# Two-layer graph network: one-hots of the second layer made half an iteration ahead, rows of the first layer scaled by ScalarE

### Which function is being tuned?

```python
x = _layernorm(x + _L0_gnn_ref(x, fc_w, attn_w, src, dst))
x = _layernorm(x + _L1_gnn_ref(x, stack([src, dst]), edge_attr_32, msg_w, msg_b, self_w, self_b))

# L0: z = h @ fc_w.T;  e = leaky_relu(es[src] + ed[dst]);  w = exp(e - max of e over the edges of dst)
#     h_out[dst] += w / sum(w) * z[src]
# L1: messages = concat([x[src], edge_attr], 1) @ msg_w + msg_b
#     out = x @ self_w + self_b + (sum of messages per dst) / max(deg, 1)
```

### What was edited?

In the second layer (VectorE):

- The second one-hots have 8 buffers in place of 4. The pairs for tiles 0 to 7 of the next iteration are made in the second half of the current one, those for tiles 8 to 15 in the first half, and additions stand between them. Before, all 16 pairs were made in the first half.
- The additions of the gathered tiles are spread over every second step, those of the counted tiles over steps 20 to 31 and the first five steps of the next iteration. Before, they came in runs of 4 and of 16.
- The first ranks are loaded into registers in seven groups for an iteration, before in five. TensorE takes the gathered batches at steps 2, 10, 18 and 26, before at 7, 15, 23 and 31, and transposes the node rows at step 12 in place of 4.

In the first layer ScalarE scales the rows of a batch with four activations, one batch ahead of TensorE's sum, where VectorE did it with one multiplication. `HY` and `OH` move into `rank_rows_t`, which makes room for the buffers.

```diff
-    NBUF = 4
+    NBUF = 8
@@ first layer, VectorE, weigh(b, i, sl)
-                v.tensor_tensor(SR[:, sl, :, 0:D], Gt[:, bass.ds((b % 2) * BT + q0, QT), :],
-                                WD[:, bass.ds(q0, QT), 0:1].to_broadcast([P, QT, D]), ALU.mult).then_inc(rows_scaled, 1)
@@ first layer, TensorE, sum_batch
+                t.wait_ge(rows_scaled, n + 1 + 2 * BB)
@@ first layer, ScalarE
+            def scale_rows(b, i, sl):
+                n = b * BB + i
+                alone(a, agg, n + 1)
+                for j in range(QT):
+                    k = bass.ds(i * QT + j, 1)
+                    w = a.activation(SR[:, sl, j:j + 1, 0:D], Gt[:, bass.ds((b % 2) * BT + i * QT + j, 1), :], ACT.Copy,
+                                     scale=WD[:, k, 0:1].rearrange("p t o -> p (t o)"))
+                w.then_inc(rows_scaled, 1)
+            def choose_and_sum(b, i, sl, last):
+                onehot_of_hi(b + 1, i, sl)
+                if not last:
+                    scale_rows(b, i + 1, 1 - sl)
+                evacuate(MPb[sl], CS, b * BB + i, mp_free)
@@ second layer, VectorE, additions and one-hots
             def add1(n, r, w, bank):
-                v.wait_ge(acc_add, n + 1)
+                v.wait_ge(acc_add, n + 2 * GT)
                 a = acc[0:D, bass.ds(r, w)]
                 v.tensor_tensor(a, bank, a, ALU.add).then_inc(acc_add, 1)
+            def count_onehots1(i, u, s):
+                v.wait_ge(counted, i * 32 + u + 1)
+                v.tensor_scalar(OHl[:, u, :], iotak[:, 0:P], lst[:, s, GT + u:GT + u + 1], None, ALU.is_equal)
+                k = u % NBUF
+                if u >= NBUF:
+                    v.wait_ge(counted, i * 32 + u + 1 + GT - NBUF)
+                v.tensor_scalar(OHk[:, k:NBUF + u + 1:NBUF + u - k, :],
+                                iotak[:, :].rearrange("p (n k) -> p n k", n=2), lst[:, s, u:u + 1], None,
+                                ALU.is_equal).then_inc(oh_made, 1)
+            def rest_of1(i, s, u, r_b, r_k):
+                n = i * 32 + (0, 2, 3, 5, 6)[u]
+                if u % 2 == 0:
+                    add_batch1(3, u // 2 + 1, r_b[u // 2], n)
+                    n = n + 1
+                add_kept1(KEPT + u, r_k[u], n)
+            KEPT = 11
+            BUILDS = {1: 8, 3: 9, 4: 10, 6: 11, 7: 12, 9: 13, 10: 14, 12: 15, 17: 0, 19: 1, 21: 2, 23: 3, 25: 4, 27: 5, 29: 6, 31: 7}
@@ second layer, VectorE, one iteration
-            def iteration1(i, loaded, s):
-                before = (s - 1) % SL
-                n0 = i * 32
-                alone(v, list_in[s], loaded)
-                for u in range(2 * GT):
-                    if u % 8 == 1:
-                        onehots1(i * QT + u // 8, s, u // 8)
-                    for first, q, done, at, n in ((8, 3, i * QT, before, 0), (16, 0, i * QT + 1, s, 4),
-                                                  (20, 1, i * QT + 2, s, 8), (28, 2, i * QT + 3, s, 28)):
-                        if u == first:
-                            alone(v, agg1, done + 2 * QT)
-                            r = ranks1(at, GT + q * QT, QT)
-                        if first <= u < first + QT:
-                            add_batch1(q, [r[u - first]], n0 + n + u - first, [u - first])
-                    if u == 24:
-                        alone(v, y_p, i + 1)
-                        r = ranks1(before, 0, GT)
-                        add_kept1(r, n0 + 3 * QT, range(GT))
-                    ...
-                    if u < GT:
-                        (the two one-hots of tile u, as count_onehots1 has them)
+            def iteration1(i, next_loaded, s):
+                after, before, before2 = (s + 1) % SL, (s - 1) % SL, (s - 2) % SL
+                n = i * 32 + 8
+                for u in range(2 * GT):
+                    if u == 0:
+                        r3, rk = ranks1(before, GT + 3 * QT + 1, QT - 1), ranks1(before2, KEPT, GT - KEPT)
+                    if u < GT - KEPT:
+                        rest_of1(i, s, u, r3, rk)
+                    if u == 6:
+                        alone(v, acc_add, i * 32 + 8 + 2 * GT)
+                        v.sem_inc(list_free, 1)
+                    for q, first in ((0, 6), (1, 14), (2, 22), (3, 30)):
+                        if u == first:
+                            alone(v, agg1, i * QT + q + 1 + 2 * QT)
+                            r = ranks1(s, GT + q * QT, QT if q < 3 else 1)
+                        if first <= u < first + 2 * QT and u % 2 == 0:
+                            add_batch1(q, (u - first) // 2, r[(u - first) // 2], n)
+                            n = n + 1
+                    if u == 15:
+                        self_in(i)
+                    if u == 17:
+                        alone(v, list_in[after], next_loaded)
+                    if u in BUILDS:
+                        count_onehots1(i if u < GT else i + 1, BUILDS[u], s if u < GT else after)
+                    if u in (4, 12, 20):
+                        onehots1(i * QT + u // 8 + 1, s, u // 8 + 1)
+                    if u == 20:
+                        rk = ranks1(before, 0, KEPT)
+                        alone(v, y_p, i + 1)
+                        self_out(i)
+                    if u > 20:
+                        add_kept1(u - 21, rk[u - 21], n)
+                        n = n + 1
+                    if u == 28:
+                        onehots1((i + 1) * QT, after, 0)
@@ second layer, TensorE, one iteration
-                    if u == 4:
+                    if u == 12:
                         alone(t, list_free, i + 3)
                         self_in(i)
-                    if u % 8 == 7:
-                        batch1(i, s, u // 8, QT, arrived, i * 32 + 4 * (u // 8) + 1)
+                    if u % 8 == 2:
+                        batch1(i, s, u // 8, QT, arrived, i * 32 + (27, 39, 44, 48)[u // 8])
```

More of the change, by code:

```diff
@@ L85, in gnn_layers @@
     assert NR * P == E and RC % CG == 0 and NP * NJ == N and D == 64
-    assert BB % 2 == 0 and NB % 2 == 0 and NHI % 2 == 0 and DI % UN == 0 and UN % SL == 0 and (NBUF + GT) * HH * W <= 2 * (NB * BB + NT) and NL == NB - 3 and RC - DI <= GI - DI
+    assert BB % 2 == 0 and NB % 2 == 0 and NHI % 2 == 0 and DI % UN == 0 and UN % SL == 0 and (NBUF + GT) * HH * W <= 2 * (NB * BB + NT + 2 * WIN) and NL == NB - 3 and RC - DI <= GI - DI
     assert NCG % 2 == 0 and N - 1 + WIN < ACCW and BT - LASTQ < GT
@@ L119, in gnn_layers @@
         idxg = sb("idxg", [P, 2, BT], I32)
-        rank_rows_t = sb("rank_rows_t", [P, NB * BB + NT], I32)
+        rank_rows_t = sb("rank_rows_t", [P, NB * BB + NT + 2 * WIN], I32)
         prev_i = sb("prev_i", [BT, NB], I32)
@@ L158, in gnn_layers @@
         WD = sb("WD", [P, BT, 2])
-        HY = sb("HY", [NHI, 2, WIN], BF16)
         L0 = sb("L0", [P, 2 * QT * CS + QT * (P + D) + 5 * P + 2 * BT])
-        OH = sb("OH", [NHI, 2, WIN], BF16)
         nhi = sb("nhi", [P, 1])
@@ L212, in gnn_layers @@
         OHk = rank_rows_t[:, 0:(NBUF + GT) * HH * W // 2].bitcast(BF16).rearrange("p (n k) -> p n k", n=NBUF + GT)
+        HY, OH = [rank_rows_t[0:NHI, NB * BB + NT + k * WIN:NB * BB + NT + (k + 1) * WIN].bitcast(BF16)
+                  .rearrange("h (s r) -> h s r", s=2) for k in range(2)]
         G = place(0, P, 2 * BT * D)
@@ L696, in _ @@
                                   (mp_free, 2), (hb_used, 2), (onehot_hi, 2), (ed_ready, 2), (list_st, 16),
-                                  (lo_r, 2), (list_free, SL - 1), (counted, GT), (evicted, 4), (summed, 1),
-                                  (sum_out, 1), (sum_t, 1), (acc_add, 1), (y_r, 1),
+                                  (lo_r, 2), (list_free, SL - 2), (counted, GT), (evicted, 4), (summed, 1),
+                                  (sum_out, 1), (sum_t, 1), (acc_add, 2 * GT), (y_r, 1),
                                   *[(s, 2) for s in rk_p + rows_r + node_p], *[(s, 6) for s in centred]):
@@ L1179, in add1, with add_batch1, add_kept1 @@
             def add1(n, r, w, bank):
-                v.wait_ge(acc_add, n + 1)
+                v.wait_ge(acc_add, n + 2 * GT)
                 a = acc[0:D, bass.ds(r, w)]
                 v.tensor_tensor(a, bank, a, ALU.add).then_inc(acc_add, 1)
[L1187 to L1193, removed]
+            def add_batch1(q, j, r, n):
+                add1(n, r, P, GBK[q % 2][:, j * P:(j + 1) * P])
+            def add_kept1(t, r, n):
+                add1(n, r, W, TB[:, t * W:(t + 1) * W])
             def self_in(c):
@@ L1200, in self_out @@
                 v.tensor_tensor(xv[:, bass.ds(c, 1), :], YB.unsqueeze(1), xv[:, bass.ds(c, 1), :], ALU.add).then_inc(y_r, 1)
-            def iteration1(i, loaded, s):
-                before = (s - 1) % SL
-                n0 = i * 32
-                alone(v, list_in[s], loaded)
-                for u in range(2 * GT):
-                    if u % 8 == 1:
-                        onehots1(i * QT + u // 8, s, u // 8)
-                    for first, q, done, at, n in ((8, 3, i * QT, before, 0), (16, 0, i * QT + 1, s, 4),
```

(65 more changed lines are left out.)

### Where does the old version spend its time?

How to read it: one execution, slowest core, us unless ns; L and a number is a source line. 1 busy time by engine, 2 the same in 40 slices (tenths; PEclk the granted TensorE clock), 3 DMA queues, 4 the chain that set the end, 5 groups by cost and what they waited for, 6 DMA issues and landing times.

```text
span 6851.8 us, 166764 instructions
## 1 busy us (share of the span) xinstructions
PE 4802.9 (70%) x37697; PEld 3837.6 (56%) x37698; DVE 4459.5 (65%) x18601; ACT 3283.4 (48%) x6793; POOL 4751.8 (69%) x4793
## 2 busy tenths in 40 slices
PE   2555666655666655656655676798998889898998
PEld 1444545544544544545544565666666666666667
DVE  4755666655666655666655675777777777777776
ACT  0433434433444433444433453566666666666662
POOL 6677777777777777777777773576666666666662
PEclk9967777767777777777776787699999999999996
DMA  2222222222222222222222222111111111111111
GB/s 67 44 38 40 40 41 39 41 38 39 40 40 39 40 39 40 40 41 39 40 39 39 40 42 46 29 28 26 25 25 25 25 25 25 25 25 25 25 25 28
DMA packets 664691, 243.01 MB, mean 35 GB/s; under 512 B 572106, under 2 KB 587764, under 8 KB 664002
## 3 DMA queue, kind: packets, MB, share of 16 engines
q0 software_dynamic: 152112, 158.10, 12.0%
q1 hardware_dynamic: 511989, 78.71, 6.6%
HBM read 221.91 MB, written 14.53 MB: 35 GB/s over the span
## 4 chain that ended last, share of the span: by engine, by line
PE 44%; issue 27%; DVE 17%; DVEq 6%; ACT 3%; ACTq 1%; POOL 1%; another core or an unknown queue 1%; DMA 1%; SPq 0%; POOLq 0%
PE MP L1289 13%; PE MP L1469 7%; DVE acc L1183 7%; PE EDP L1368 6%; PE MP L1287 4%; PE MP L1480 3%; DVEq L1174 3%; PE EDP L1463 2%; PE HB L1463 2%; PE HB L1357 2%; DVEq L1183 2%; DVE rank_rows_t L1230 2%; DVE L L943 1%; DVE U L968 1%; PE HB L1440 1%
## 5 line engine op out<-in xcount | busy, mean ns | idle before, releaser
L629 POOL DMA_INDIRECT arena<-in_x_dram,idxg x3125 | 3123.2, 999 | 1019.9 <-issue 942.1
L681 POOL DMA_INDIRECT arena<-x_by_node,pair x1589 | 1550.2, 976 | 798.4 <-issue 480.0
L1560 ACT ACTIVATE acc<-MP 99x511 f32 x782 | 467.2, 597 | 1912.0 <-PE MP L1289 1911.0
L1469 PE MATMUL MP<-arena 128*128 128x192 bf16 x9457 | 1299.4, 262 | 0.0
L943 DVE SCALAR_TENSOR_TENSOR L<-iota,loT,EDP 128x128 f32<-128x128 f32 x3136 | 954.6, 340 | 461.1 <-PE EDP L1368 455.5
L1287 PE MATMUL MP<-zrow 1*99 1x512 bf16 x782 | 356.5, 456 | 1265.0 <-DVE U L968 934.7
L1645 ACT ACTIVATE arena<-HB 128x392 bf16<-128x392 f32 x1536 | 752.7, 497 | 726.2 <-PE HB L1463 724.2
L1289 PE MATMUL MP<-U,L 128*99 128x128 f32 x6256 | 1075.9, 326 | 0.0
L1469 PEld LDWEIGHTS MP<-arena 128*128 128x128 bf16 x9457 | 936.0, 106 | 201.8 <-issue 46.4
L1289 PEld LDWEIGHTS MP<-U,L 128*99 128x99 f32 x6256 | 878.6, 198 | 210.6 <-issue 210.6
L1287 PEld LDWEIGHTS MP<-zrow 1*99 1x99 bf16 x782 | 98.9, 126 | 1370.4 <-DVE U L968 920.7
(11 more groups left out here) (283 smaller groups left out, 6130.5 us busy)
## 6 DMA issues: line engine op xcount, KB each, us to landing
arena<-in_x_dram,idxg POOLq DMA_INDIRECT x3125, 2.4
L<-in_edge_attr_dram SPq DMA_DIRECT2D x781, 64.0 KB
arena<-x_by_node,pair POOLq DMA_INDIRECT x1589, 2.4
tile_lists<-lsb SPq DMA_DIRECT2D x25, 128.0 KB, 2.2
acc<-in_x_dram SPq DMA_DIRECT2D x1, 3104.0 KB
pair<-tile_lists SPq DMA_DIRECT2D x96, 32.0 KB
arena<-in_x_dram SPq DMA_DIRECT2D x13, 224.0 KB
x_by_node<-arena SPq DMA_DIRECT2D x13, 224.0 KB
```

The lines of the kernel that those rows point to most:

```text
L629: g.indirect_dma_start(Gt[:, half * BT + k * GT + j, :], None, x[:, :], bass.IndirectOffsetOnAxis(ap=idxg[:, half, k * GT + j:k * GT + j + ...
L681: g.indirect_dma_start(ring[:, s % 2 * GT + j, :], None, x1_dram[:, :], bass.IndirectOffsetOnAxis(ap=lst_idx[:, s, 2 * GT + j:2 * GT + j + ...
L1469: mm = t.matmul(SB, A[half][:, h, :], X[:, half * HH + h, :], start=(half == 0 and h == 0), stop=(half == 1 and h == HH - 1), skip_group_c ...
```

### What were the times without the change?

| | us |
|---|---|
| median of 3 runs | 6839.31 (6838.92 to 6849.84) |
| profiled execution | 6853.83 |
| its span | 6851.8 |

### What was predicted before the run?

GpSimd's issue was taken to fill the first layer; in the second no engine did, TensorE and VectorE holding each other up. 6839 - 260 (second layer) - 40 (first) = 6540 us, range 6450 to 6660.

### Did it help?

Run time went down by 2.6%.

| | us |
|---|---|
| median of 4 runs | 6662.02 (6653.24 to 6672.78) |
| before, timed beside it | 6839.11 (6834.71 to 6849.84) |
| ratio | 0.974, interval 0.9721 to 0.9758 |
| span of the profiled execution | 6669.6 (before 6851.8) |

The kernel is 2.6% faster, 177 us. The forecast was 299 us.

What follows compares the result with a forecast made beforehand.

Steps and rivals of the forecast that it cites:

- 260 us for the second layer: Second layer: each of 96 iterations was to fall by 2.7 us, from about 24 us, 260 us in all.
- 40 us for the first: First layer: gathers, grown 0.06 us over their shortest, were to shorten with one of three wide VectorE operations gone: 40 us.
- Pairs made ahead remove TensorE's wait and most of the slow stretch: Second layer, TensorE: the 2.2 us one-hot wait and most of about 4.5 us at half clock go: about 4 us.
- 21.3 us: Second layer: the iteration time taken after the change, with VectorE near 21 us, GpSimd 20.4 us and TensorE 20 us.
- 0.3 us for two more register groups: Second layer, VectorE: cost per iteration of two more groups of register loads, 0.3 us, set against 2 us saved.
- A one-hot fills the 0.13 us gap between additions, 2 us saved: Second layer, VectorE: one-hots between additions save 2 us of 22.5 us of work and gaps in an iteration.
- GpSimd needs 20.4 us: Second layer: an iteration's 16 gathers, 0.97 + 0.31 us each, take GpSimd 20.4 us.
- The way to slower: First layer: ScalarE's activations lengthen each of 784 batches by 0.5 us, holding GpSimd: over 300 us, 6950 us; slower 0.04.

### Why the gain was 177 us and not 299 us

**The main cause of the gain** is that VectorE makes half of the pairs of one-hots before TensorE's iteration wants them, so TensorE waits less and above all at a higher clock. An iteration of the second layer fell from 23.99 to 22.52 us, 141 us over 96. TensorE waits for almost nothing but pairs: 21.5 us of matmuls and 2.5 us of that wait made up the 24.0 us before, 20.4 us and 2.0 us make up 22.4 of the 22.5 us now. So the wait gave 0.5 us. The other 1.1 us is the granted clock: TensorE's busy time fell from 21.5 us at a mean clock of 0.93 to 19.9 us in the ten of 16 iterations that now run at 1.00 and 21.2 us in the others. Spreading the additions is not the cause: with the pairs still made ahead and the additions of the middle and the end of an iteration put back in runs, the mean iteration was the same 22.51 us (time ratio 0.9747 beside 0.974). TensorE's new steps for the gathered batches, and the eight additions at the start of an iteration, were in both kernels and weren't taken apart from the pairs, so their share isn't shown. The first layer gives the other 42 us: alone, its part of the change measured 0.9945, 37 us. The forecast had 260 us for the second layer and 40 us for the first, so what is missing is missing in the second.

**"Pairs made ahead remove TensorE's wait and most of the slow stretch": this step failed.** The prediction left TensorE at 20 us. Its wait for one-hots fell from 2.5 to 2.0 us in an iteration, not to nothing, and in about a third of the iterations the clock still dropped. The wait only moved, from the start of the pairs to the end of the lead. Eight pairs are ready as an iteration begins, and the ninth is made after VectorE has loaded eight ranks into registers, for which it stands 1.82 us. TensorE uses up the lead and waits 0.68 + 0.64 + 0.35 us, or nearly that. After such waits its granted clock halves in five of 16 iterations; in this one it is 0.50 from 5538.4 to 5541.8 us, and the eight matmuls of a gathered batch take 1.90 us in the chain and not 1.02 us:

```profile
5537.61 0.43 DVE rank_rows_t L1206
5538.08 0.34 PE EDP L1494
5538.42 0.54 PE MP L1500 x4
5538.96 1.90 PE MP L1511 x8
```

Iterations at a mean clock of 0.93 take 1.3 us more than those at 1.00: 5/16 x 1.3 = 0.4 us of the 1.2 us by which the mean iteration missed 21.3 us. The readings behind this step were off too: the wait before was 2.5 us (2.2 us is the wait ahead of the matmuls into `HB` alone, without those into `EDP`), and the stretch at half clock lasted 3.4 us and not 4.5 us (5506.1 to 5509.5 us in the kernel before), which is 1.7 us lost and not 2 us.

**"0.3 us for two more register groups": the term that was mis-sized.** The forecast allowed 0.3 us for both groups together; before, one group of four ranks took 0.34 to 0.35 us of VectorE's sequencer. What counts is whether VectorE still has work that was issued ahead of the load. Before, the largest group, 16 ranks in 1.10 us, was loaded where VectorE stood 1.16 us:

```profile
5519.14 2.77 DVE L1183 TENSOR_TENSOR acc<-PF,acc 64x8 f32 x10 [1.16 <-issue]
```

Now the eight ranks at the start of an iteration stop it for 1.82 us, just where TensorE lives on the lead. Without these eight loads (eight additions then go to a wrong rank, the work is the same) TensorE's wait for pairs all but went, and the mean iteration fell by 1.20 us, from 22.52 to 21.32 us. The kernel took 6578.23 us (ratio 0.9616), 84 us less, not 115 us, mainly because GpSimd was then 21 gathers further behind when the iterations ended, and what follows them took 17 us longer. With the loads in place but pairs ahead of them that wait for nothing, the stop was 0.23 us. The loop's turn is a smaller matter: it took 27.5 us before, 27.4 us after, and still 26.5 us without the eight loads.

The Trainium skill, "Advanced Engine Details and Errata", section "Engine Queue Depths", gives VectorE a queue of eight instructions. By that, a load is hidden only as long as the queue holds work issued ahead of it; the 0.23 us and 1.82 us agree with it, and no run here shows the depth.

**"A one-hot fills the 0.13 us gap between additions, 2 us saved": true where one looks, worth nothing in the sum.** At the full clock an ordinary iteration with spread additions takes 21.9 us, with the additions in runs 22.3 us, where TensorE also waits 0.7 us for the one-hots of the gathered batches. But with dependent additions between the pairs VectorE has little work issued ahead, which bares the rank loads (1.82 us against 0.23 us), and a third of the iterations fall to a clock of 0.93, which none does with the additions in runs but at the loop's turn. The two cancel: both kernels average 22.5 us.

**"GpSimd needs 20.4 us": too low, but not what set the time.** A gather grew from 0.968 to 1.014 us, so 16 of them take 16 x (1.014 + 0.30) = 21.0 us. With one gather of 16 left out, and TensorE's work kept, the time stayed at 6668.85 us (0.9747), so they aren't the bound at 22.5 us. They are the next one: with the rank loads gone GpSimd waits for nothing, and 16 x (1.03 + 0.30) = 21.3 us is the iteration. Leaving out the gather as well takes 134 us more, to 6444.41 us, with GpSimd still full and TensorE all but full. That the mean without the eight loads, 21.32 us, is the 21.3 us of the forecast is luck: the forecast had VectorE as the bound there and GpSimd at 20.4 us.

**The first layer: right in size, by luck, and mostly wrong in cause.** I expected 40 us back, since a gather is longer beside VectorE's wide operations and one of three goes; the second layer starts 42 us earlier, and GpSimd's 3,125 gathers sum to 3073.4 us in place of 3123.2 us. The 40 us came from no row: 3,125 x 0.06 us is 187 us, and a third of that is 62 us. That wide operations lengthen a gather is so: before, one that started during an elementwise operation with both inputs in SBUF took 1.06 to 1.22 us on average, and one that started during an operation that reads PSUM took 0.945 us (0 of 588 over 1.0 us). But the multiplication's own part was 21 us of 148 us, and with such a multiplication put back on VectorE the kernel kept more than half of the first layer's gain: 15 of 37 us returned by the medians, 5 of 42 us in the profiled executions. It again cost the gathers 20 us by itself, and those that met the one-hots then cost 14 us less than without it. So most of the gain is that gathers meet the one-hots in another phase, and what shifts them stays open.

The Trainium skill, "SBUF — State Buffer", section "Who interferes with whom", states that a VectorE instruction with two SBUF inputs contends with a GpSimd instruction that reads SBUF, and one with at most one such input, outside the two-port modes, doesn't. The durations above agree with it.

**The way to slower, in which GpSimd is held for rows that ScalarE hasn't scaled yet, didn't happen.** ScalarE's four activations of 0.33 us raised its busy time by 699 us, and GpSimd was held behind them for 4.3 us in all 3,125 gathers. The price given to it didn't add up either: 6839 us and over 300 us are over 7139 us, not 6950 us.

### What carries over to other kernels?

Work made ahead helps only as far as the lead lasts: look at what the producing engine does when the lead is being used up, and keep register loads and waits out of that place. Spreading dependent instructions fills their gaps, but leaves little issued work to hide a register load behind; put a register load behind a stretch of independent instructions. Before a time is forecast from one engine, add up the next two, and recount their instructions under the new overlap: here three engines stood within 2 us of each other, and the cut of one gather was worth 0 us or 134 us, depending on whether the stop ahead of it was there.

### What did the runs show of the hardware?

- Loading eight ranks into VectorE's registers, in two loads, took 0.76 and 1.20 us of its sequencer and stopped the engine for 1.82 us, or for 0.23 us where independent instructions had been issued ahead.
- An indirect gather of 0.94 us took 1.22 us on average when it started during VectorE's 0.68 us one-hots from SBUF, and 1.06 to 1.08 us during the 0.42 us products; during an operation with an operand in PSUM it took 0.945 us.
- TensorE's short waits of 0.68, 0.64 and 0.35 us left the clock at 1.00 in one iteration (5500 to 5522 us), and 0.61, 0.64 and 0.35 us were followed by half clock in the next. Iterations differ by 1.3 us for it, in a pattern that repeats, with few exceptions, with every 16.
